# The expert stage's first three up products, moved into the end of the attention stage before it

**Profile.** How to read it: one execution, slowest core, us unless ns; L and a number is a source line. 1 busy time by engine, 2 the same in 40 slices (tenths; PEclk the granted TensorE clock), 3 DMA queues, 4 the chain that set the end, 5 groups by cost and what they waited for, 6 DMA issues and landing times. The chain is left out here.

```text
span 562.2 us, 10537 instructions; the slowest of 8 cores (554.9 to 562.2 us)
## 1 busy us (share of the span) xinstructions
PE 510.9 (91%) x3500; PEld 451.1 (80%) x3500; DVE 397.1 (71%) x1009; ACT 334.8 (60%) x809; POOL 293.5 (52%) x335
## 2 busy tenths in 40 slices
PE   2877999999999899997999987999999996799996
PEld 2766879889888798886888876999999996476774
DVE  4876687666886676886777452799999895375452
ACT  2675776574885794885775442667766652045453
POOL 1246497163495675765655020677876772224441
PEclk9998999999999999997999998999999999699998
DMA  7561100200301403000001112999878730000000
GB/s 186 139 189 30 38 1 2 94 1 1 94 2 44 164 1 94 2 2 0 2 1 40 35 39 92 285 275 328 260 250 249 232 94 0 1 0 2 1 2 16
DMA packets 24601, 46.25 MB, mean 82 GB/s; under 512 B 3666, under 2 KB 17388, under 8 KB 24548
## 3 DMA queue, kind: packets, MB, share of 16 engines
q1 hardware_dynamic: 24548, 45.58, 26.9%
HBM read 45.35 MB, written 0.22 MB: 81 GB/s over the span
## 5 line engine op out<-in xcount | busy, mean ns | idle before, releaser
L2039 POOL TENSOR_TENSOR e_gl<-e_gf,e_gh 128x212 fp32r<-128x212 f32 x56 | 49.0, 878 | 44.5 <-ACT e_gh L1918 44.3
L795 ACT ACTIVATE l_pr<-l_pr,l_nm 120x964 f32<-120x964 f32 (+4 forms) x56 | 56.1, 1001 | 27.1 <-DVE l_nm L967 26.8
L803 ACT ACTIVATE l_pth<-l_psP 128x480 fp32r<-128x480 f32 (+2 forms) x104 | 50.6, 536 | 34.6 <-PE l_psP L637 34.6
L967 DVE CUSTOM_DVE_ANT_0 l_pr<-l_psS,g_mask 120x964 f32<-120x964 f32 (+3 forms) x48 | 55.2, 1150 | 17.9 <-PE l_psS L67 17.8
L973 DVE TENSOR_TENSOR l_ptl<-l_psP,l_pth 128x480 fp32r<-128x480 f32 (+2 forms) x104 | 59.5, 609 | 7.3 <-ACT l_pth L803 7.2
L65 PE MATMUL l_psO<-l_pth,l_vh 128*128 128x240 f32 (+1 forms) x192 | 57.3, 298 | 2.0 <-DVE l_ptl L973 1.9
L65 PE MATMUL e_psU<-e_xth,e_uhi 128*128 128x212 f32 x200 | 54.8, 274 | 0.1
L1147 POOL TENSOR_SCALAR l_diag<-g_ident,l_rr 120x120 f32<-120x120 f32 x48 | 27.6, 586 | 52.3 <-DVE l_rr L982 52.1
L67 PE MATMUL e_psU<-e_xth,e_ulo 128*128 128x212 f32 x200 | 54.7, 274 | 0.0
L66 PE MATMUL e_psU<-e_xtl,e_uhi 128*128 128x212 f32 x200 | 54.7, 274 | 0.0
L66 PE MATMUL l_psO<-l_ptl,l_vh 128*128 128x240 f32 (+1 forms) x192 | 53.7, 280 | 0.0
(11 more groups left out here) (286 smaller groups left out, 1612.7 us busy)
## 6 DMA issues: line engine op xcount, KB each, us to landing
g_w_raw<-in_w_experts SPq DMA_DIRECT2D x14, 768.0 KB, 5.7
e_w_more<-in_w_experts SPq DMA_DIRECT2D x14, 768.0 KB, 6.0
c_w_raw<-in_w_experts SPq DMA_DIRECT2D x8, 384.0 KB, 7.6
c_raw<-in_w_qkv_c SPq DMA_DIRECT2D x8, 328.0 KB, 5.9
l_wraw<-in_w_qkv_b SPq DMA_DIRECT2D x4, 512.0 KB, 4.4
l_woraw<-in_w_o_b SPq DMA_DIRECT2D x4, 512.0 KB, 5.6
l_wraw<-in_w_qkv_a SPq DMA_DIRECT2D x4, 512.0 KB, 6.6
l_woraw<-in_w_o_a SPq DMA_DIRECT2D x4, 512.0 KB, 4.0
```

The lines of the kernel that those rows point to most:

```text
L795: act.activation(x, x, ACT.Exp, scale=-1.0, bias=nm[0:r, c:c + 1], accum_out=rs[0:r, s:s + 1]).then_inc(probs, 1)
L803: act.activation(split_probs(pth, s, b), bank_of(s, b), ACT.Copy).then_inc(pt_hi, 1)
L967: dve.tensor_tensor_reduce(out=pr[0:r, s % NPR, 0:n], in0=psS[0:r, 0:n], in1=m, scale=-1.0, scalar=BIG, op0=ALU.add, op1=ALU.min, accum_ou ...
L2039: pool.tensor_tensor(gl[:, n % G4, :], gf[:, n % G4, :], gh[:, n % G4, :].bitcast(F32), ALU.subtract).then_inc(g_lo, 1)
```

**Old kernel.**

- time, median of 3: 562.53 us
- the profiled execution: 564.01 us, span 562.2 us on its slowest core
- spans of the 8 cores: 554.9 to 562.2 us
- busy share: PE 91%, PEld 80%, DVE 71%, ACT 60%, POOL 52%
- DMA: 46.25 MB, mean 82 GB/s

**Computes.**

```python
x = o @ wo + residual            # the inner attention of layer 0
residual = x
h = rmsnorm(x, ff_ln_w)
ht = h.reshape(-1, Dx)
logits = ht @ gate_w
top_vals, top_idx = jax.lax.top_k(logits, K)
gates = jax.nn.softmax(top_vals, axis=-1)
for e in range(E):               # 8 experts, FF = 896
    we = jnp.sum(gates * (top_idx == e), axis=-1)
    ye = jax.nn.silu(ht @ w1[e]) * (ht @ w3[e]) @ w2[e]
    out = out + we[:, None] * ye
```

**Change tried.** Three PSUM banks now belong to the whole program, and so does the semaphore of the up products. The attention stage uses two of them for scores and one for turned tiles, the expert stage uses all three for up products, and layer 1 takes them over too. TensorE makes up products 0, 1 and 2 in steps 58, 60 and 61 of the attention stage. The ring has four slots throughout; slots 2 and 3 first hold a rotary table of the attention, and groups 2 and 3 are loaded into them after the table's last use. ScalarE runs one Silu on a spare element in step 61. At the start of the expert stage ScalarE and VectorE take products 0 to 2 before or among their first weight splits. The semaphore of the adapter loads is split in two.

```diff
+        self.raw = S.sb("w_raw", [P, ring, self.GB * self.BLOCK])
-    def more_slots(self, S, n):
...
+    UP_EARLY = (58, 60, 61)
...
-        tk = {"a": S.sb("tka", [P, NT, 3, D]), "b": S.sb("tkb", [P, NT, 2, D])}
+        tk = {"a": G["W"].raw[:, 2:4, :].rearrange("p u (t c d) -> p (u t) c d", c=3, d=D), "b": S.sb("tkb", [P, NT, 2, D])}
-        psS = S.ps("psS", (P, T))
-        psP = [S.ps(f"psP{i}") for i in range(NPB)]
+        psS = G["wide_bank"]
+        psP = [G["banks"][2], *[S.ps(f"psP{i}") for i in range(1, NPB)]]
...
+                if i == NGR:
+                    sp.wait_ge(d_lo, 4 * NGR)
+                    for j in range(2, G["W"].ring):
+                        G["W"].load(sp, j)
                 if 0 <= i - 2 < NGR:
                     out_weights(i - 2)
...
-                    for j in range(G["W"].ring):
+                    for j in range(2):
                         G["W"].load(sp, j)
...
+            def up_early(n):
+
+                i, b = divmod(n, ExpertWeights.GB)
+                if b == 0:
+                    G["W"].wait_loaded(pe, i)
+                if n == 0:
+                    pe.wait_ge(x2_copied, len(SLOTS))
+                    pe.wait_ge(negmax, S_)
+                if n == 2:
+                    wait_fill_used(pe, max(f for f in range(len(fills)) if f % NPB == 0))
+                for j in range(2):
+                    for k in range(KT):
+                        c = b * ExpertWeights.BLOCK + (k * 2 + j) * P
+                        mm = pe.matmul(G["banks"][n][:, j * NS:(j + 1) * NS], G["W"].slot(i)[:, c:c + P], G["xt"][:, k, :],
+                                       start=k == 0, stop=k == KT - 1)
+                mm.then_inc(G["up"], 1)
...
             for s in range(FIRST, END):
+                if s in UP_EARLY:
+                    up_early(UP_EARLY.index(s))
                 if 0 <= s < S_:
                     score(s)
...
+                if s == UP_EARLY[-1]:
+                    act.activation(warm[:], G["ident"][:, 0:1], ACT.Silu)
...
-            for n in range(STEPS + LAG):
-                if n < STEPS:
+            for n in range(LOGITS, STEPS + LAG):
+                if NU <= n < STEPS:
                     up(n)
...
-            act.activation(xth[:], xt[:], ACT.Copy).then_inc(xt_hi, 1)
+            gate_tanh(0)
+            gate_tanh(1)
             for i in range(AHEAD):
                 weights(i)
+            gate_tanh(2)
+            act.activation(xth[:], xt[:], ACT.Copy).then_inc(xt_hi, 1)
             for n in range(STEPS + 2):
-                if n < STEPS:
+                if NU <= n < STEPS:
                     gate_tanh(n)
...
+            multiply(0)
+            multiply(1)
             dve.memset(R["val"][:], 0.0)
...
-            dve.wait_ge(xt_hi, 1)
-            dve.tensor_tensor(xtl[:], xt[:], xth[:].bitcast(F32), ALU.subtract).then_inc(xt_lo, 1)
...
-                if n < STEPS:
+                if 2 <= n < STEPS:
                     multiply(n)
+                if n == 2:
+                    dve.wait_ge(xt_hi, 1)
+                    dve.tensor_tensor(xtl[:], xt[:], xth[:].bitcast(F32), ALU.subtract).then_inc(xt_lo, 1)
...
-        G["W"] = ExpertWeights(S, a["w_experts0"], 2)
+        G["W"] = ExpertWeights(S, a["w_experts0"], 4)
+        banks = S.ps("banks", (P, 3 * 512))
+        G["banks"], G["up"] = [banks[:, b * 512:(b + 1) * 512] for b in range(3)], S.sem("up")
+        G["wide_bank"] = banks[:, 0:T]
```

More of the change, by code:

```diff
@@ L186, in __init__ @@
         self.w, self.ring, self.groups = w, ring, w.shape[0]
-        raw = S.sb("w_raw", [P, ring, self.GB * self.BLOCK])
-        self.slots = [raw[:, j, :] for j in range(ring)]
+        self.raw = S.sb("w_raw", [P, ring, self.GB * self.BLOCK])
+        self.slots = [self.raw[:, j, :] for j in range(ring)]
         self.loaded = [S.sem(f"w_loaded{i}") for i in range(ring)]
         self.block_in = S.sem("w_block_in")
-    def more_slots(self, S, n):
[L194 to L197, removed]
     def slot(self, i):
@@ L1284, in layer1 @@
         R = router_buffers(S)
-        psS, psP = [S.ps(f"psS{i}") for i in range(2)], [S.ps(f"psP{i}") for i in range(2)]
+        psS, psP = G["banks"][0:2], [G["banks"][2], S.ps("psP1")]
         psO, psU, psY, psJ = S.ps("psO"), S.ps("psU"), S.ps("psY"), S.ps("psJ")
@@ L1728, in layer0_experts @@
     with Scope(nc, "e0") as S:
-        early = W.ring
-        W.more_slots(S, 2)
         whi, wlo = S.sb("whi", [P, RING, GB, HID], F32R), S.sb("wlo", [P, RING, GB, HID], F32R)
@@ L1737, in layer0_experts @@
         R = router_buffers(S)
-        psU = [S.ps(f"psU{i}") for i in range(NU)]
+        psU = G["banks"]
         psY = [[S.ps(f"psY{i}{t}") for t in range(2)] for i in range(2)]
@@ L1745, in layer0_experts @@
         u_hi, u_lo, u_rest, xt_hi, xt_lo = S.sem("u_hi"), S.sem("u_lo"), S.sem("u_rest"), S.sem("xt_hi"), S.sem("xt_lo")
-        up_s, th_s, mul_s, g_hi, g_lo = S.sem("up"), S.sem("th"), S.sem("mul"), S.sem("g_hi"), S.sem("g_lo")
+        up_s, th_s, mul_s, g_hi, g_lo = G["up"], S.sem("th"), S.sem("mul"), S.sem("g_hi"), S.sem("g_lo")
         down_s, y_out = S.sem("down"), S.sem("y_out")
         sig, mixed = S.sem("sig"), S.sem("mixed")
-        lr_in, lh_hi, lh_lo = S.sem("lr_in"), S.sem("lh_hi"), S.sem("lh_lo")
+        lr_in, lh_hi, lh_lo = [S.sem(f"lr_in{i}") for i in range(2)], S.sem("lh_hi"), S.sem("lh_lo")
         fold_mm, folded = S.sem("fold_mm"), S.sem("folded")
@@ L1767, in _ @@
         def _(sp):
-            for i in range(early, W.ring):
-                W.load(sp, i)
             sp.dma_start(gl1[:], a["gate_lora1"]).then_inc(gate1_in, 16)
@@ L1786, in _ @@
                         src = a["lora1"][2 * c:2 * c + 2, :, :].rearrange("e r n -> r e n")
-                        sp.dma_start(L["lr"][o * R1:(o + 1) * R1, es, :], src).then_inc(lr_in, 16)
+                        sp.dma_start(L["lr"][o * R1:(o + 1) * R1, es, :], src).then_inc(lr_in[c % 2], 16)
                 elif j in BLOCKS_AT:
@@ L1902, in adapters_high @@
             def adapters_high(e):
-                act.wait_ge(lr_in, 16 * 3 * (e // 2 + 1))
+                act.wait_ge(lr_in[e // 2 % 2], 16 * 3 * (e // 4 + 1))
                 if e >= E // 2:
```

**Effect.** Run time went down by 0.63%.

The changed kernel took 559.67 us, against 562.78 us for the kernel before (medians of 16 runs each). In some runs of either kernel the cores of one die (half of the chip, four cores) run several per cent longer at a lower clock, and ratios and averages here leave such runs out. The ratio is 0.9937, with a 95% interval of 0.9924 to 0.9950. That is 3.5 us less by the ratio and 3.1 by the two medians, and the new time is inside the forecast range of 556.8 to 561.9.

The account below looks back on a forecast made before the run. TensorE was taken to bound the seam and the rest of the expert stage. Product 6 coming 4.3 to 5 us sooner, less a 1.1 us late start, gave 3.5 us net, most of it kept: 559.2 us, between 556.8 and 561.9.

Parts of the forecast that it names:

- a net 3.5 us: At the stage seam: up product 6 comes 4.3 to 5 us sooner, less 1.1 us of late stage start.
- The first product fits the hole of 1.94 us.: Attention, before the last value products: a 1.60 us up product fits in TensorE's idle 1.94 us.
- The second outlasts its hole of 1.27 us and moves the projection by 0.33 us.: Attention, before the last projection: a 1.60 us up product is 0.33 us longer than its hole, delaying the projection by that.
- The expert stage starts 1.1 us late.: At the barrier: third product ends at 345.4, so the expert stage starts at about 346.5, 1.1 us late.
- The products cost 6.22 us behind the barrier, because the granted clock is low there.: Head of expert stage: first three up products, 24 matmuls, take 6.22 us because the granted clock is only 0.82.
- the 13.25 us from the start to product 6: Expert stage of the kernel before: up product 6, first of split parts, stood 13.25 us behind the start.
- A chain through ScalarE and GpSimd holds product 6 at 8.3 to 9 us behind the start.: Expert stage: group 3's split hangs on a ScalarE chain starting at the barrier; product 6 at 8.3 to 9 us.
- the 7 us that the forecast gave TensorE's own work: Expert stage: TensorE's remaining work ahead of up product 6 takes about 7 us.
- The forecast's saving of 4.3 to 5 us: Expert stage: up product 6 comes 8.3 to 9 us behind the start instead of 13.25, 4.3 to 5 us sooner.
- The loads help the refills.: Expert stage: loads of groups 2 and 3 leave a window where the DMA share was 1.03, helping refills; no time given.
- the way to a slower kernel that was named: Expert stage: refills from group 4 onward come hardly earlier, wanted 3.5 us sooner; 563.5 us; slower by over 0.5%: chance 0.06.
- the two loads put ahead of the output weights: Attention: these loads delay a projection, part of the slower case of 563.5 us.

Follow-up runs that it names:

- the first four experiments: Changed kernel with late loads of groups 2 and 3; products put back; third product behind the barrier; Silu left out: ratios to kernel before 1.0011, 1.0035, 0.9937, 0.9980.

**Why the forecast came out right, and where its terms were off.**

A drop below is a stretch in which a core's granted TensorE clock is down from 2.4 to 1.2 GHz.

**The main cause.** The gain is TensorE's three up products, 24 plain matmuls, taken from behind the barrier, where TensorE had no break, and laid into idle time ahead of it. At full clock they held TensorE for 4.38 us behind the barrier. From the end of the last projection to the first split up product (product 6) it was 13.47 us before and 9.89 us after on cores whose clock stayed up, 15.16 and 11.58 us where it fell once: 3.58 us less at either level. The whole time fell by 0.63% (interval 0.50 to 0.76%), 3.5 us. With the early loads kept but the products put back, the distance was 13.47 to 13.50 us again on seven cores (15.17 on one with a drop), and the time was not below that of the kernel before (ratio 1.0035).

**What makes it possible.** With the products early but weight groups 2 and 3 loaded at the start of the expert stage, TensorE waited 1.6 to 2.0 us on four cores and 3.1 to 3.2 us on the other four for group 2, the distance was 11.95 to 14.90 us, and the time was that of the kernel before (ratio 1.0011, 0.9980 to 1.0042). With the Silu in step 61 left out, so that ScalarE loads its table behind the barrier, the distance was 11.17 us where the clock stayed up, 1.28 more. So two of the change's side parts carry the gain though neither has one of its own: they take away waits that only appear once the products are gone.

**Step by step.** The forecast was 559.2 us, by a net 3.5 us off the 562.53 us of the kernel before, most of which was expected to stay.

- *The first product fits the hole of 1.94 us.* It did: the last value products now wait 0.50 us.
- *The second outlasts its hole of 1.27 us and moves the projection by 0.33 us.* Wrong: from the last value products to the projection's end it was 8.75 us before and after. The projection started 0.05 us after its input was ready, as before. A matmul's listed duration overlaps the next one's: on core 1 the product started at 338.70, before the listed end of the work ahead of it (338.30 + 0.57), and the projection started 1.44 us later, not 1.60. So the difference of a block's length and a hole's length is no delay.
- *The expert stage starts 1.1 us late.* The mechanism was right, the size was not: 0.65 us (from 1.91 to 2.56 us behind the projection). TensorE goes on 1.13 us after the last engine's last instruction, VectorE's addition before and the third product after, and that product ended 0.65 us later. Of the 0.45 us too much, 0.33 is the delay of the step above that didn't come.
- *The products cost 6.22 us behind the barrier, because the granted clock is low there.* The row was read rightly and taken for the rule. It came from a core with a clock drop; 3 of 8 cores had one there, and on the others the same block was 4.54 us. The same holds for the 13.25 us from the start to product 6, which was 11.56 us at full clock.
- *A chain through ScalarE and GpSimd holds product 6 at 8.3 to 9 us behind the start.* Wrong: it came at 7.32 us at full clock, near the 7 us that the forecast gave TensorE's own work, and at 9.02 with a drop, and TensorE set both. On core 0 GpSimd's half of the split ended at 347.66 us, 1.16 us before TensorE took it; on core 1, with a drop, it was 1.60 us (353.84 and 355.44). The forecast's saving of 4.3 to 5 us set a core with a drop against an estimate without one; the measured one, like against like, is 4.24.
- *The loads help the refills.* Under-weighted: they were not a help but a condition. That the freed ring slots would be short of time, the way to a slower kernel that was named, did not happen: the split up products took 109.8 and 109.9 us from first to last. Nor did the two loads put ahead of the output weights delay the projection, which started 0.05 us after its input in both kernels.

So the net came out right by luck: a saving put at 4.3 to 5 us for the wrong reason (4.24 measured) met a delay put at 1.1 us (0.65 measured).

**The table load.** It takes 1.28 us in the trace, and with the Silu left out, so that it stood behind the barrier, it cost 1.28 us. The Trainium skill, *ScalarE: Activation LUTs*, section "What ACT_TABLE_LOAD costs", gives about 1283 ns for the load itself; the trace agrees. To that the section adds about 1380 ns of drain for every switch of table; this case shows none, and the measurement decides: with the Silu left out the load ran from 346.06 to 347.34 us on core 0 and the activation began at 347.36, and the distance to product 6 grew by the load alone.

**What stays open.** With the products put back but the early loads, the shared banks and the Silu kept, the kernel was a little slower than the one before (ratio 1.0035, 1.0004 to 1.0066), and with one unused extra product in the attention's hole likewise (1.0025, 1.0011 to 1.0040). The stretch around the stage change doesn't show it: from the last value products to up product 6 it was 23.45 and 23.28 us on average over the cores, against 23.46 in the kernel before. The cores' mean span is up by 0.2 and 0.7 us, less than the time of the slowest core (1.8 and 1.4 us by the medians of undisturbed runs). No run separated the parts.

**What to carry to other kernels.**

Work that stands alone at the head of a stage behind a barrier can be moved into waits of the stage before, if its inputs are there; price it from the engine's holes, and price the barrier from the end of its last engine, not from the moved block's length. A product that outlasted the last addition by 0.65 us still saved 0.72 us net, because all of it would have stood behind the barrier. Before taking work off the head of a stage, list what that work was hiding: here a transfer and a table load, and without the early transfer the time gained was lost, and without the early table load about a third of the saving at the seam (1.28 of 3.58 us).

When many cores run one program, read a distance on all of them and sort the cores by granted clock before subtracting.

**What the runs showed of the hardware.**

The granted clock fell to 1.2 GHz at some places and only on part of the cores, and each drop cost 1.6 to 1.7 us. One such place was the last value products, behind a hole of 1.94 us: the clock fell on 3 of 8 cores in the kernel before, on 3 of 8 when it ran again, and on 5 of 8 with the products put back, 11 of 24. With an up product in that hole (0.50 us idle) it fell there on none of 40 core records from five kernels. The Trainium skill, *TensorE: Matmul & The Clock Gate*, section "What's actually happening", describes a gate that passes the array a full or a halved clock according to how busy TensorE has been; the trace agrees with the two levels, 1.00 and 0.50 in its rows.

Filling the hole doesn't do away with the drop by itself. With one unused product there and nothing else early, 5 of 8 cores had their drop at the head of the next stage, where 1 of 8 had it without, and the time didn't fall. Counting both places, a drop came on 6 of 8 cores in each of the three records with the expert stage's products all in their old place and the hole open, and on 9 of 24 in the three with all three products early. With two products early it was 5 of 8, on three of them one that lasted twice as long. Whether the smaller count is the shorter idle time or chance is not settled.

In the profiled runs the fewer drops show: the stretch from the last value products to up product 6 shortened by 4.19 us on the average core, 3.58 us of moved work and about 0.6 us of drops (6 cores before, 3 after). That is most of what the dies' medians fell by, 4.3 us on average. These are the dies of the kernel before:

```profile
die 0 (median of its cores): 558.6 us, clock 0.978
die 1 (median of its cores): 557.4 us, clock 0.980
```

And these of the changed one:

```profile
die 0 (median of its cores): 554.1 us, clock 0.980
die 1 (median of its cores): 553.3 us, clock 0.981
```

Over all undisturbed runs the cores' mean span fell as much, from 557.9 us (8 runs of the kernel before, beside the first four experiments) to 553.6 us (15 runs), but their mean granted clock was 0.980 in both, so these runs neither confirm nor exclude that drops became fewer.
